# FFN depthwise convolution: three chunks in four moved from TensorE to VectorE and ScalarE

## The diff under test

In tiles 2 to 7 only each fourth chunk keeps its taps on TensorE. For the others ScalarE reads `pA` twice, once for the bf16 copy and once to write the middle tap to `Hs` in f32, and VectorE adds the two outer taps in place; SiLU then works in place. `Ab` grows from 4 to 12 buffers, `pA` from 2 to 3, and `pC` falls from 2 to 1 for all tiles. GpSimd multiplies `Hs` by the token scale in place, in eight groups, and VectorE rounds by adding and subtracting 12582912. The maxima are four of eight chunks each. The transposes move from the middle of the first half of the second projection to its end, the broadcast into the second half; row statistics and output rows are spread over the loop.

```diff
+RMAGIC = 12582912.0
 
 
 ...
+    RA = 12
+    Ab = [sb(st5, f"Ab_{i}", [128, 258], BF16) for i in range(RA)]
     Hs = sb(st5, "Hs", [128, HCH * TS], F32)
-    Hi = [sb(st5, f"Hi_{i}", [128, 4 * TS], I16) for i in range(3)]
     H2q = [sb(st5, f"H2q_{i}", [128, HCH * TS], BF16) for i in range(2)]
-    apar = sb(st5, "apar", [128, 5 * TS], F32)
+    apar = sb(st5, "apar", [128, 4 * TS], F32)
 ...
-    pA = [ps(st5, f"pA_{i}", [128, 512], F32) for i in range(2)]
-    pC = [ps(st5, f"pC_{i}", [128, 512], F32) for i in range(2)]
+    pA = [ps(st5, f"pA_{i}", [128, 512], F32) for i in range(3)]
+    pC = ps(st5, "pC", [128, 512], F32)
 ...
+    def on_pe(n):
+        return n < 2 * HCH or n % 4 == 0
+    pe_count = list(itertools.accumulate(int(on_pe(n)) for n in range(NCK)))
+    def act_order(s):
+        order, todo = [], []
+        for h in range(HCH):
+            order.append(("A", h))
+            if h >= 2 and on_pe(s * HCH + h - 2):
+                order.append(("S", h - 2))
+            if not on_pe(s * HCH + h):
+                todo.append(h)
+            if h >= 8 and h % 2 == 1 and todo:
+                order.append(("S", todo.pop(0)))
+        for h in (HCH - 2, HCH - 1):
+            if on_pe(s * HCH + h):
+                order.append(("S", h))
+        return order + [("S", h) for h in todo]
+    silu_at = [[h for k, h in act_order(s) if k == "S"] for s in range(NS)]
+    def conv_done(e, n):
+        if on_pe(n):
+            e.wait_ge(s_cmm, pe_count[n])
+        else:
+            e.wait_ge(s_cvd, n + 1 - pe_count[n])
+    def silu_done(e, s, hs):
+        e.wait_ge(s_silu, s * HCH + max(silu_at[s].index(h) for h in hs) + 1)
+    def tap(k, h):
+        return cws[:, 3 * h + k:3 * h + k + 1]
 
 ...
-                if n >= 2:
-                    e.wait_ge(s_aev, n - 1)
+                if n >= 3:
+                    e.wait_ge(s_aev, n - 2)
                 for d in range(NC):
-                    ins = e.matmul(pA[n % 2][:, 0:258],
+                    ins = e.matmul(pA[n % 3][:, 0:258],
                                    w1r[:, d * DH + h * 128:d * DH + (h + 1) * 128],
                                    x3w[s % 2][:, d * 260 + 1:d * 260 + 259],
                                    start=(d == 0), stop=(d == NC - 1))
                 ins.then_inc(s_amm, 1)
 
             def conv_chunk(n):
-                h = n % HCH
+                sl, h = n // HCH, n % HCH
                 e.wait_ge(s_aev, n + 1)
-                if n >= 2:
-                    e.wait_ge(s_silu, n - 1)
-                if n >= HCH and h == 0:
-                    e.wait_ge(s_dgr, n // HCH)
-                if n >= HCH and h == 1:
-                    e.wait_ge(s_sxB, n // HCH)
+                before = [c for c in range(h) if on_pe(sl * HCH + c)]
+                if before:
+                    silu_done(e, sl, before[-1:])
+                elif sl >= 1:
+                    e.wait_ge(s_sxB, sl)
                 for k in range(3):
-                    ins = e.matmul(pC[n % 2][:, 0:TS], dg(k, h),
-                                   Ab[n % 4][:, k:k + TS], start=(k == 0), stop=(k == 2))
+                    ins = e.matmul(pC[:, 0:TS], dg(k, h),
+                                   Ab[n % RA][:, k:k + TS], start=(k == 0), stop=(k == 2))
                 ins.then_inc(s_cmm, 1)
 
             def scale_transposes(s):
                 e.wait_ge(s_amx, s + 1)
-                e.transpose(pC[0][:, 0:128], amx[:, 0:128], idenf[:])
-                e.transpose(pC[0][:, 128:256], amx[:, 128:256], idenf[:]).then_inc(s_vtr, 1)
+                e.transpose(pC[:, 0:128], amx[:, 0:128], idenf[:])
+                e.transpose(pC[:, 128:256], amx[:, 128:256], idenf[:]).then_inc(s_vtr, 1)
 
             def scale_broadcast(s):
                 e.wait_ge(s_dgr, s + 1)
-                e.matmul(pC[1][:, 0:TS], ones2[:, :], dgr[:, :], start=True, stop=True
+                e.matmul(pC[:, 256:512], ones2[:, :], dgr[:, :], start=True, stop=True
                          ).then_inc(s_bc, 1)
 
 ...
-                    conv_chunk(n)
-                if s == 0:
-                    scale_transposes(0)
-                    scale_broadcast(0)
-                else:
+                    if n == HCH:
+                        scale_transposes(0)
+                        scale_broadcast(0)
+                    if on_pe(n):
+                        conv_chunk(n)
+                if s >= 1:
                     for i in range(2):
                         for h in range(HCH):
                             mm2_chunk(s - 1, i, h)
-                            if i == 0 and h == 15:
+                            if i == 0 and h == 31:
                                 scale_transposes(s)
-                            if i == 0 and h == 27:
+                            if i == 1 and h == 8:
                                 scale_broadcast(s)
 ...
             def a_evac(n):
+                sl, h = n // HCH, n % HCH
                 e.wait_ge(s_amm, n + 1)
-                if n >= 4:
-                    e.wait_ge(s_cmm, n - 3)
-                e.copy(Ab[n % 4][:, :], pA[n % 2][:, 0:258]).then_inc(s_aev, 1)
-
-            a_evac(0)
-            a_evac(1)
-            for n in range(NCK):
-                s, h = n // HCH, n % HCH
-                if n + 2 < NCK:
-                    a_evac(n + 2)
-                e.wait_ge(s_cmm, n + 1)
-                if s >= 1:
-                    e.wait_ge(s_hi, (s - 1) * 8 + h // 4 + 1)
-                e.activation(out=Hs[:, h * TS:(h + 1) * TS],
-                             in_=pC[n % 2][:, 0:TS], func=AF.Silu,
+                if n >= RA:
+                    conv_done(e, n - RA)
+                ins = e.copy(Ab[n % RA][:, :], pA[n % 3][:, 0:258])
+                if not on_pe(n):
+                    e.wait_ge(s_h2q, (sl - 1) * 8 + h // 4 + 1)
+                    ins = e.activation(out=Hs[:, h * TS:(h + 1) * TS], in_=pA[n % 3][:, 1:1 + TS],
+                                       func=AF.Identity, bias=0.0, scale=tap(1, h))
+                ins.then_inc(s_aev, 1)
+            def silu(n):
+                sl, h = n // HCH, n % HCH
+                hx = Hs[:, h * TS:(h + 1) * TS]
+                conv_done(e, n)
+                if on_pe(n) and sl >= 1:
+                    e.wait_ge(s_h2q, (sl - 1) * 8 + h // 4 + 1)
+                e.activation(out=hx, in_=pC[:, 0:TS] if on_pe(n) else hx, func=AF.Silu,
                              bias=cbs[:, h:h + 1], scale=mwc[:, 0:1]).then_inc(s_silu, 1)
+            for s in range(NS):
+                for kind, h in act_order(s):
+                    if kind == "A":
+                        a_evac(s * HCH + h)
+                    else:
+                        silu(s * HCH + h)
 
 ...
+            def row_power(sm, i):
+                e.wait_ge(s_vae, 2 * sm + i + 1)
+                e.tensor_tensor(rsq[:, i:i + 1], vae[:, i:i + 1], mhalf[:, i:i + 1], ALU.pow
+                                ).then_inc(s_rsq, 1)
+            def quant_scale(g):
+                e.wait_ge(s_sxB, g // 8 + 1)
+                hx = Hs[:, (g % 8) * 4 * TS:(g % 8 + 1) * 4 * TS].rearrange("p (a q) -> p a q", q=TS)
+                e.tensor_tensor(hx, hx, sxB4, ALU.mult).then_inc(s_hi, 1)
+            for s in range(NS):
+                if s >= 1:
+                    row_power(s - 1, 0)
+                for g in range(8 * s, 8 * s + 3):
+                    quant_scale(g)
+                if s >= 1:
+                    row_power(s - 1, 1)
+                for g in range(8 * s + 3, 8 * s + 8):
+                    quant_scale(g)
+                if s + 2 < NS:
+                    halo_cols(s + 2)
+            row_power(NS - 1, 0)
+            row_power(NS - 1, 1)
 
 ...
-            def out_rows(sm):
-                row_stats(sm, 0)
-                if sm < NS - 2:
-                    row_stats(sm, 1)
-                    row_out(sm, 0)
-                else:
-                    row_out(sm, 0)
-                    row_stats(sm, 1)
-                row_out(sm, 1)
+            def conv(n):
+                h = n % HCH
+                hx = Hs[:, h * TS:(h + 1) * TS]
+                e.wait_ge(s_aev, n + 1)
+                ownwait(e.scalar_tensor_tensor(out=hx, in0=Ab[n % RA][:, 0:TS], scalar=tap(0, h),
+                                               in1=hx, op0=ALU.mult, op1=ALU.add))
+                e.scalar_tensor_tensor(out=hx, in0=Ab[n % RA][:, 2:2 + TS], scalar=tap(2, h),
+                                       in1=hx, op0=ALU.mult, op1=ALU.add).then_inc(s_cvd, 1)
 
             def quant_round(g):
                 e.wait_ge(s_hi, g + 1)
                 if g >= 16:
                     e.wait_ge(s_mm2, 2 * (g // 8 - 1))
-                e.tensor_copy(H2q[(g // 8) % 2][:, (g % 8) * 4 * TS:(g % 8 + 1) * 4 * TS],
-                              Hi[g % 3][:, :]).then_inc(s_h2q, 1)
+                e.tensor_scalar(out=H2q[(g // 8) % 2][:, (g % 8) * 4 * TS:(g % 8 + 1) * 4 * TS],
```

(114 more changed lines are left out.)

## What the kernel has to compute

```python
def act_quant(x):
    scale = 127.0 / jnp.clip(jnp.max(jnp.abs(x), axis=-1, keepdims=True), 1e-05)
    return jnp.clip(jnp.round(x * scale), -128, 127) / scale
def weight_quant(w):
    scale = 1.0 / jnp.clip(jnp.mean(jnp.abs(w)), 1e-05)
    return jnp.clip(jnp.round(w * scale), -1, 1) / scale
...
h = bit_linear(x, w1)                        # quantised x times ternary w1
h = depthwise_conv1d(h.transpose(0, 2, 1), conv_w, conv_b)   # three taps along the tokens
h = h.transpose(0, 2, 1)
h = jax.nn.silu(h)
return bit_linear(h, w2)                     # per-token scale over all 4096, then ternary w2
...
x = x + _layernorm(_L0_ffn_ref(_layernorm(x, axis=-1), ...), axis=-1)
```

## Baseline

| | |
|---|---|
| median of 3 runs | 1089.11 us (1088.64 to 1092.53) |
| profiled execution: time, span of its slowest core | 1089.72 us, 1088.1 us |
| busy, share of the span: TensorE, VectorE, ScalarE, GpSimd | 87%, 64%, 48%, 12% |
| chain that ended last: TensorE, VectorE | 46%, 4% |
| of it, first projection, second projection, taps | 20%, 18%, 7% |
| from 720 to 740 us: TensorE, VectorE, ScalarE, GpSimd busy | 20.00, 7.39, 14.86, 0.00 us |
| from 760 to 780 us: the same | 20.00, 15.18, 0.34, 0.55 us |

### Profiler output for the unedited kernel

One profiled execution on the slowest core, in us unless ns is written; L12 is line 12 of the kernel. 1 busy time (PEld: TensorE's weight loads), 2 busy tenths in 40 slices (PEclk: granted clock), 3 DMA queues, 4 the chain that ended last, 5 costly groups with the idle time before them and its releaser, 6 DMA issues.

```text
span 1088.1 us, 21110 instructions; the slowest of 8 cores (1073.1 to 1088.1 us)
## 1 busy us (share of the span) xinstructions
PE 943.8 (87%) x6612; PEld 584.6 (54%) x6612; DVE 700.5 (64%) x1173; ACT 520.4 (48%) x1011; POOL 136.0 (12%) x154
## 2 busy tenths in 40 slices
PE   0498969999998777761979999999999999999996
PEld 0243435555555233331768668587684866848632
DVE  2593578888884577765589874654747537475463
ACT  1116237887888356654546427064270642706300
POOL 2230100000000455553000000000000000000000
PEclk9998989999998888885889999999999999999999
DMA  9749599999971345563563501020110201002021
GB/s 184 146 145 283 117 278 239 263 262 256 265 223 47 153 133 185 156 177 125 198 210 110 182 27 53 20 79 20 40 40 20 79 20 54 27 1 79 1 71 46
DMA packets 74669, 136.34 MB, mean 125 GB/s; under 512 B 38338, under 2 KB 42690, under 8 KB 74564
## 3 DMA queue, kind: packets, MB, share of 16 engines
q1 hardware_dynamic: 55668, 126.52, 37.0%
q0 software_dynamic: 18896, 8.49, 6.7%
HBM read 118.31 MB, written 25.17 MB: 132 GB/s over the span
## 4 chain that ended last, share of the span: by engine, by line
PE 46%; DVE 4%; issue 2%; ACT 0%; DVEq 0%; POOL 0%; POOLq 0%; ACTq 0%
PE pA L988 20%; PE pM L1026 18%; PE pC L1004 7%; DVE apar L1190 2%; PE pC L1015 0%; DVE B2all L1172 0%; DVE st L1119 0%; DVE Hi L1217 0%; ACT Hs L1076 0%; DVE x4b L1138 0%; DVE x2re L1132 0%; DVE t16f L1166 0%; PE pC L1010 0%; DVE apar L1182 0%; DVE H2q L1157 0%
## 5 line engine op out<-in xcount | busy, mean ns | idle before, releaser
L988 PE MATMUL pA<-x3w,w1r 128*128 128x258 bf16 x2048 | 274.7, 277 | 4.9 <-POOL x3w L1093 4.7
L1026 PE MATMUL pM<-B2all,H2q 128*128 128x512 fp8e4 x1024 | 226.4, 381 | 2.4 <-DVE x4b L1138 2.4
L1065 ACT CAST Ab<-pA 128x258 bf16<-128x258 f32 x256 | 96.3, 376 | 266.9 <-PE pA L988 263.8
L988 PEld LDWEIGHTS pA<-x3w,w1r 128*128 128x128 fp8e4 x2048 | 200.4, 98 | 38.2 <-issue 5.9
L1190 DVE TENSOR_REDUCE apar<-Hs 128x256 f32<-128x2048 f32 (+2 forms) x40 | 116.5, 2912 | 120.3 <-ACT Hs L1076 118.9
L1026 PEld LDWEIGHTS pM<-B2all,H2q 128*128 128x128 bf16 x1024 | 100.4, 98 | 121.3 <-issue 5.4
L1076 ACT ACTIVATE Hs<-pC,cbs,mwc 128x256 f32<-128x256 f32 x256 | 145.1, 567 | 1.5 <-issue 0.7
L421 ACT ACTIVATE Ex<-pS,negC 128x384 bf16<-128x384 f32 (+1 forms) x256 | 129.5, 567 | 33.8 <-PE pS L319 33.5
L1004 PE MATMUL pC<-Ab,diag 128*128 128x256 bf16 x768 | 125.8, 273 | 0.5 <-ACT Hs L1076 0.5
L765 PE MATMUL po<-wvs,aT 128*128 128x512 bf16 x256 | 74.4, 443 | 10.1 <-ACT aT L782 9.9
L1004 PEld LDWEIGHTS pC<-Ab,diag 128*128 128x128 bf16 x768 | 74.6, 97 | 12.1 <-issue 0.8
(11 more groups left out here) (131 smaller groups left out, 1107.3 us busy)
## 6 DMA issues: line engine op xcount, KB each, us to landing
wst<-w1t SPq DMA_DIRECT2D x64, 512.0 KB, 6.6
wst<-w2t SPq DMA_DIRECT2D x32, 512.0 KB, 6.0
xin<-x SPq DMA_DIRECT2D x16, 512.0 KB, 4.6
xre<-x SPq DMA_DIRECT2D x16, 512.0 KB, 5.6
x2sp<-x2f SPq DMA_DIRECT2D x16, 512.0 KB, 6.1
x2re<-w2t SPq DMA_DIRECT2D x16, 512.0 KB, 4.5
x4b<-w2t SPq DMA_DIRECT2D x16, 512.0 KB, 5.7
x2re<-x2sp SPq DMA_DIRECT2D x16, 512.0 KB, 4.7
```

What stands on the lines that cost most here:

```text
L988: ins = e.matmul(pA[n % 2][:, 0:258], w1r[:, d * DH + h * 128:d * DH + (h + 1) * 128], x3w[s % 2][:, d * 260 + 1:d * 260 + 259], start=(d ...
L1026: ins = e.matmul(pM[i * 2 + ofs][:, :], H2q[sm % 2][:, h * TS + i * 128:h * TS + (i + 1) * 128], w2r[:, h * D + ofs * 512:h * D + (ofs + 1 ...
L1065: e.copy(Ab[n % 4][:, :], pA[n % 2][:, 0:258]).then_inc(s_aev, 1)
```

## Expected

TensorE bounded later tiles at 67.4 us; afterwards a ScalarE, VectorE, TensorE chain of 32.6 + 18.4 + 0.8 + 14.4 = 66.2 us. Six tiles gain 7 us, the second 5, the last loses 3: net about 9, 1080 us (1058 to 1098).

## Timing with the edit

Change in run time: +5.5%.

The changed kernel takes 1149.93 us (median; 1145.39 to 1154.67) against 1090.32 us: 1.0546 times as long, 95% interval 1.0497 to 1.0595. The profiled execution has a span of 1147.2 us, 59.1 us more.

A forecast was written before the change was run, and what follows sets the result against it.

The forecast's parts named there:

- GpSimd's eight scalings: In each later tile, GpSimd's multiplies by the token scale, 2.7 us each, were to be hidden except on the last tile.
- some 3 us on the last tile: On the last tile, the second projection was to wait this long because GpSimd's scalings are not hidden there.
- the 7.7 us per tile: In the six later tiles, TensorE time removed by moving 24 chunks' taps at 0.32 us each; 46 us in all.
- ScalarE's last SiLU: End of a tile's chunk phase, expected 30.7 to 35 us after it begins, 32.6 us as the likely value.
- 18.4 us of VectorE: After the last SiLU: a maximum over eight chunks, six convolved chunks, two more maxima and the joins.
- half a projection: After VectorE's work, TensorE was to have 14.4 us of the second projection left, the transposes standing after its first half.
- the second tile was to gain about 5 us: In the second tile, eight scalings of 1.22 us each were to leave a busy VectorE, gaining about 5 us.
- The way to end slower that I named: In later tiles, ScalarE needs 4.9 us per four chunks: 69 us per tile, 1099 us in all; slower had 0.25.

## Afterwards

### Why the prediction was wrong

Forecast: 1080 us, a little faster. Measured: 1149.93 us against 1090.32.

**The main cause.** While GpSimd multiplies in SBUF, VectorE's taps, roundings and row update are held, about one of them passing per multiply: a tap takes 2.4 to 2.6 us in place of 0.48. GpSimd is busy with the multiplies for some 21 us of each tile, and a row update, four of the eight roundings and four tap operations (the third to the sixth of the tile) stand beside them. With the multiply cut to 32 of 1024 columns and all else kept, the kernel took 1088.47 us, 61 us less than the changed kernel. Per tile, from the end of one tile's maxima to that of the next: 67.42 us before; 66.87 with the multiply cut; 68.47 with five one-column powers in place of each multiply, which keep GpSimd's pace and leave out nearly all of its memory traffic; 75.35 as changed. So with the scaling all but left out the change gains 0.55 us per tile; by difference the wait for GpSimd's results costs 1.6 us and the holding 6.9.

**The step that failed** was that GpSimd's eight scalings of 2.7 us each are hidden: I put them at nothing, but for some 3 us on the last tile. The runs showed 8.5 us per tile in its place (75.35 against 66.87 with the multiply cut). The scalings' length was right (2.6 us), and their results did come almost in time. What I didn't ask is what they do to the engine that works meanwhile. I priced VectorE's operations from tiles of the kernel before, in which GpSimd was busy 1.93 of 67.42 us, so no row of them could show the price beside a multiply.

The Trainium skill has this rule in "SBUF — State Buffer", section "Who interferes with whom": VectorE and GpSimd share a pair of SBUF ports, and a VectorE operation with two SBUF inputs contends with a GpSimd instruction that reads SBUF and not with one that only writes. By the same section of the Trainium skill casts and tensor-scalar operations can contend too, when their operands meet the conditions of VectorE's two-port modes. The runs agree: beside a fill of a scratch buffer, put on GpSimd in place of each multiply, the two-input taps took 0.48 us and a rounding 2.99; beside a multiply both were held (2.58 and 2.85); an operation with one of its two tensor inputs in PSUM was not (1.41 us for two).

**Right:** that most of the 7.7 us per tile that the moved taps take off TensorE would not arrive. I had ScalarE's last SiLU, then 18.4 us of VectorE, then half a projection in a row, 66.2 us per tile. With the multiply cut to 32 columns that chain appears as drawn: 18.8 us of VectorE after the SiLU that ends the chunk phase, and a tile of 66.87 us. That the sums agree so closely is in part luck: in one tile (768.13 to 835.79 us) the chunk phase took 31.2 us where I had 32.6, and what precedes it on TensorE, from the end of the last tile's maxima, 17.6 where I had 15.2, since TensorE ran slower after its wait for the maxima (granted clock 0.58 from 768.70 to 775.90 us).

**Wrong, too:** the second tile was to gain about 5 us, since eight scalings of 1.22 us leave VectorE. It lost 12.4 us (66.3 against 53.9), because the ternary weights and roundings made there are held as well. Eight multiplies, and a pair of ternary operations beside them and after them:

```profile
574.80 21.19 POOL L1153 TENSOR_TENSOR Hs<-Hs,sxB 128x1024 f32<-128x1024 f32 x8 [55.41 <-DVE sxB L1303]
...
588.19 5.60 DVE L1236 TENSOR_SCALAR B2all<-t16f 128x1024 fp8e4<-128x1024 int16 x2
...
597.75 1.28 DVE L1236 TENSOR_SCALAR B2all<-t16f 128x1024 fp8e4<-128x1024 int16 x2
```

With the multiply cut the second tile took 54.1 us (573.9 to 628.0), so it doesn't gain without the holding either. One sign of why is that its chunks started 1.35 us apart in place of 1.22, with one buffer for the taps' accumulator in place of two: over 32 chunks 4.2 us by estimate. No run took that by itself, so it stays open. On the last tile the second projection waited 4.1 us for its roundings where I had some 3.

**The way to end slower that I named** (ScalarE at 4.9 us per four chunks, 1099 us) isn't what happened: in a tile of the changed kernel ScalarE is busy 35.3 of 75.3 us, and its longest waits are for VectorE (21.3 and 8.6 us in that tile).

**Neither half alone does all of the harm.** With the taps back on TensorE and the scaling still on GpSimd the kernel took 1097.94 us, though roundings were held to 2.1 us, since VectorE had 23 us to spare per tile. With the scaling back on VectorE and the taps moved it took 1119.14 us, 2.3% more than before, and 71.6 us per tile, with nothing held: VectorE then bounds the tile by its own work. With the scaling on GpSimd, as changed, a tile takes another 3.7 us.

### What to carry to other kernels

Before work is split between VectorE and GpSimd, lay their SBUF operations side by side in time: here each GpSimd multiply of 2.5 us let through about one two-input or tensor-scalar VectorE operation, of 0.48 to 0.75 us by itself. Beside such operations the time in which GpSimd is busy is mostly lost to VectorE. A GpSimd operation that only writes let the two-input taps through and still held the tensor-scalar ones. A duration is only a price for a neighbourhood like the one that it was read in. And when a suspect takes 14.6 us of an engine's time in a tile, taking it away gives back less (8.5 us here), as far as other waits take its place.

### What the hardware showed that I had not expected

- GpSimd is the one that keeps its time: five multiplies back to back took 12.68 us, 2.54 each, with VectorE operations waiting between them; its add of the same size in the attention part of the kernel before took 2.71.
- A wait of TensorE costs beyond its length: after 6.9 us of waiting the granted clock was 0.68 on average from 862.34 to 868.70 us, so partly at the lower of its two levels (1.2 and 2.4 GHz), and 18 second matmuls took 5.66 us where they take 3.89 at the full clock, 1.8 us more per tile. The cost does not follow from the wait's length alone: with the multiply cut to 32 columns the wait was 4.96 us in each of five tiles, and by the timeline the 18 after it took from 5.25 to 6.83 us (at 6.83, a granted clock of 0.58 from 768.70 to 775.90 us), against 5.86 for the 18 above.
- SiLU in place from SBUF takes 0.61 us, from PSUM 0.57; the middle tap on ScalarE 0.49 us.
